# Seven half-width products in the down projections of tiles 0 to 2

## What was changed

For tiles 0 to 2 the down product is computed in blocks: the weight slice as 2x2 blocks (halves of the contraction by halves of the 256 output rows), the activations as 2x2 blocks (halves of the contraction by halves of the tokens), and seven products of blocks, each 16 matmuls of 256 tokens, in place of eight. The block sums of the weights are made by GpSimd in fp8 in the loop of tile 0 (`dsum`) and stored; those of the activations by VectorE in f16, three in steps 8 to 15 of the loop (`zt`), the fourth behind the loop's last product (`zt4`). ScalarE copies intermediate results out of PSUM, and VectorE adds them (`dy`, `dz`). The ring of gate and up weights goes from 4 slices to 3, the down weights are loaded in slices of 256 KB, half of tile 1's and 2's scalings move from the down stage into the next loop, two of four scalings of the next tile's input (`qz`) move behind the loop, and GpSimd scales the odd blocks of tile 3. The down products of tile 3 keep their eight.

```diff
@@ -492,14 +492,21 @@
                     yield "G", t, g, use()
             if t == 0 and i == 0:
                 for s in range(2):
-                    yield "ldn", 0, s, None
-                for s in range(2):
                     yield "lx", 0, s, None
+            if t == 0 and i < 4:
+                yield "da", 0, i, None
+            if t == 0:
+                yield "dsum", 0, i, None
+            if t == 1 and i == 4:
+                for w in range(4):
+                    yield "ldn", 0, w, None
             if i:
                 yield "hv", t, i - 1, None
             if t == 1 and i < 8:
                 yield "hz", 0, 2 * i, None
                 yield "hz", 0, 2 * i + 1, None
+            if t > 1 and i < 8:
+                yield "hz", t - 1, 8 + i, None
             if t:
                 yield "hr", t - 1, i, None
             if t + 1 < NT and 4 <= i < 8:
@@ -508,9 +515,11 @@
             if t + 1 < NT and 4 <= i < 8:
                 yield "qv", t + 1, i - 4, None
             yield "ha", t, i, None
+            if 0 < t <= SEVEN and i >= 8:
+                yield "zt", t - 1, i - 8, None
             if i == 15 and t:
                 yield "hv", t, i, None
-            s = 16 * t + i + 4
+            s = 16 * t + i + 3
             if s < 16 * NT:
                 yield "lgu", s // 16, s % 16, None
             if t + 1 < NT:
...
+                split = 0 < t <= SEVEN
+                if 11 + late <= i < 15 + late - 2 * split:
+                    yield "qz", t + 1, i - 11 - late + 2 * split, None
             if t and i == 15:
-                for j in range(4):
+                for j in range(2):
                     yield "ls", t - 1, j, None
+                for q in range(8 if t <= SEVEN else 0):
+                    yield "zt4", t - 1, q, None
+                for q in range(2 if t <= SEVEN and t + 1 < NT else 0):
+                    yield "qz", t + 1, q, None
+                for w in range(28 * (t - 1) + 4, 28 * (t - 1) + 8) if t < NT - 1 else ():
+                    yield "ldn", 0, w, None
...
+SEVEN = 3
+DOWN_ORDER = [(4 * n + j, a) for n in range(NT) for j in range(4)
+              for a in ((0, 4, 5, 1, 6, 7, 3) if n < SEVEN else (0, 1, 2, 3))]
...
+def down_seven(t, use):
+    n, last = t - 1, t == NT - 1
+    def scaled(a, b):
+        for q in range(a, b):
+            yield "hz", t, q, None
+        if last:
+            for q in range(a, b):
+                yield "hr", t, q, None
+    for j in range(4):
+        yield "dn", n, j, use()
+        if j == 0:
+            yield "ht", t, 0, None
+        yield "dm", n, j, None
+        for w in slices_behind(4 * n + j):
+            yield "ldn", 0, w, None
+        if j == 0:
+            yield "hb", t, 0, None
+        if j:
+            yield from results_done(n, j - 1, last)
+        yield "dy", n, j, None
+        if j < 3:
+            at = (0, 6, 11, 16) if last else (0, 3, 6, 8)
+            yield from scaled(at[j], at[j + 1])
+    if last:
+        for w in range(DOWN_FIRST[12] + 4, DOWN_FIRST[12] + 8):
+            yield "ldn", 0, w, None
+    yield from results_done(n, 3, last)
...
+def on_gpsimd(n, i):
+    return SEVEN == NT - 1 and n == NT - 1 and i % 2 == 1
...
+def down_product(e, k, n, i, c):
+    m, s = k.sem, 4 * n + i
+    u = USE[("dn", n, i)]
+    w = DOWN_FIRST[s] + c
+    b11, b21, b22, t3 = ((k.z2, 16 * h, t0, TW) for h, t0 in ((0, 0), (1, 0), (1, 256), (0, 256)))
+    t1, t2, t4 = ((x, 0, 0, 256) for x in (k.t1, k.t2, t4_of(k, n)))
+    z, k0, t0, step = (b11, t1, t2, b21, t3, b22, t4)[c]
+    low, high, left = bank(k, u, 1)[:, 0:256], bank(k, u, 0)[:, 256:512], bank(k, u, 0)[:, 0:256]
+    out = (low, high, low, left, low, high, low)[c]
+    wait_down_load(e, k, w)
+    if c > 1:
+        e.wait_ge(m["dsn"], 4 * s + (0, 0, 1, 2, 3, 2, 4)[c])
+    for q in range(16):
+        if i == 0 and q % 2 == 0:
+            if c in (0, 3, 5):
+                e.wait_ge(m["hr"], 16 * n + q // 2 + (1 if c == 0 else 9))
+            else:
+                e.wait_ge(m["zt"], 32 * n + (24 + q // 2 + 1 if c == 6 else 3 * (q // 2) + {1: 1, 4: 2, 2: 3}[c]))
+        o = (k0 + q) * step + t0
+        mm = e.matmul(out, down_slice(k, w)[:, q * 128:(q + 1) * 128], z[:, o:o + 256],
+                      start=c < 2 and q == 0, stop=q == 15, skip_group_check=True)
+    if c == 6:
+        mm.then_inc(m["full%d" % slot_of(u)], 1)
+    else:
+        mm.then_inc(m["dp"], 1)
...
+        if on_gpsimd(n, i):
+            return
         e.tensor_tensor(halves(p), halves(p), twice(k.sx[:, :]), ALU.mult)
     if what == "hr":
         e.drain()
+        if on_gpsimd(n, i):
+            e.wait_ge(m["hzp"], i // 2 + 1)
...
+    if what == "zt":
+        b11, b12, b21, b22 = (z_block(k, h, t0, i) for h, t0 in ((0, 0), (0, 1), (1, 0), (1, 1)))
+        t1, t2 = t_block(k.t1, i), t_block(k.t2, i)
+        if n == 0 and i == 0:
+            e.wait_ge(m["dss0"], 16 * 8)
+            e.wait_ge(m["dss1"], 16 * 8)
+        e.drain()
+        e.tensor_tensor(t1, b12, b11, ALU.subtract).then_inc(m["zt"], 1)
+        e.tensor_tensor(b12, b22, b12, ALU.subtract).then_inc(m["zt"], 1)
+        e.drain()
+        e.tensor_tensor(t2, b12, b11, ALU.add).then_inc(m["zt"], 1)
+    if what == "zt4":
+        if i == 0:
+            e.drain()
+            wait_full(e, k, USE[("U", n + 1, 15)])
+        e.tensor_tensor(t_block(t4_of(k, n), i), z_block(k, 1, 0, i), t_block(k.t2, i), ALU.subtract
+                        ).then_inc(m["zt"], 1)
+    if what == "dy":
+        s = 4 * n + i
+        y, td, u = k.gt[s % 2], k.td[n % 2], USE[("dn", n, i)]
+        e.wait_ge(m["dsn"], 4 * s + 4)
+        e.tensor_tensor(y[:, 768:1024], y[:, 768:1024], y[:, 512:768], ALU.add)
+        wait_full(e, k, u)
+        e.tensor_tensor(y[:, 0:TW], bank(k, u, 0), y[:, 0:TW], ALU.add)
+        e.drain()
+        e.tensor_tensor(y[:, 512:768], bank(k, u, 1)[:, 0:256], td[:, 0:256], ALU.mult
+                        ).then_inc(m["free%d" % slot_of(u)], 1)
+        e.tensor_tensor(y[:, 768:1024], y[:, 768:1024], td[:, 256:512], ALU.mult)
+        e.tensor_tensor(y[:, 0:TW], y[:, 0:TW], td[:, :], ALU.mult).then_inc(m["dyd"], 1)
+    if what == "dz":
+        s = 4 * n + i
+        y, sF, xF = k.gt[s % 2][:, :], s_pair(k, i), k.xF[:, (s % 2) * 1024:(s % 2) * 1024 + 1024]
+        e.wait_ge(m["sl%d" % i], 16 * (n + 1))
+        e.wait_ge(m["dsi"], s + 1)
+        e.tensor_tensor(sF, sF, y, ALU.mult)
+        e.wait_ge(m["xo%d" % (s % 2)], 16 * (s // 2 + 1))
+        e.drain()
+        e.tensor_tensor(xF, xF, sF, ALU.add).then_inc(m["fin"], 1)
...
+    if what in ("dn", "dm") and n < SEVEN:
+        s = 4 * n + i
+        y, u = k.gt[s % 2], USE[("dn", n, i)]
+        low, high = bank(k, u, 1)[:, 0:256], bank(k, u, 0)[:, 256:512]
+        if what == "dn":
+            if i < 2:
+                wait_free(e, k, USE[("U", n + 1, 14 + i)])
+            else:
+                e.wait_ge(m["fin"], s - 1)
+        for c, src, o in ((0, low, 0), (1, high, 512), (2, low, 256)) if what == "dn" else ((4, low, 768),):
+            e.wait_ge(m["dp"], products_done(s, c))
+            e.activation(y[:, o:o + 256], src, AF.Copy).then_inc(m["dsn"], 1)
+    if what == "dz":
+        y = k.gt[(4 * n + i) % 2][:, :]
+        e.wait_ge(m["dyd"], 4 * n + i + 1)
+        e.activation(y, y, AF.Silu).then_inc(m["dsi"], 1)
...
+def gpsimd_down_sum(e, k, j, c):
+    m = k.sem
+    a11, a12, a21, a22 = (k.dA[:, j * 8192 + a * 2048:j * 8192 + (a + 1) * 2048] for a in range(4))
+    s1, s2, s3, s4 = (k.dS[:, j % 2 * 8192 + a * 2048:j % 2 * 8192 + (a + 1) * 2048] for a in range(4))
+    if c == 0:
+        e.wait_ge(m["dal%d" % j], 16)
+        if j > 1:
+            e.wait_ge(m["dss%d" % (j % 2)], 16 * 4)
+    else:
+        e.drain()
+    out, x, y, op = ((s1, a21, a22, ALU.add), (s2, s1, a11, ALU.subtract), (s3, a11, a21, ALU.subtract),
+                     (s4, a12, s2, ALU.subtract))[c]
+    e.tensor_tensor(out, x, y, op, saturate=False).then_inc(m["dsd"], 1)
+    e.wait_ge(m["dsd"], 4 * j + c + 1)
+    e.dma_start(out=k.qdn[j, :, (4 + c) * 2048:(5 + c) * 2048], in_=out).then_inc(m["dss%d" % (j % 2)], 16)
...
-        k.gu = sb(st, "gu", [128, 4 * 4096], F8)
+        k.gu = sb(st, "gu", [128, 3 * 4096], F8)
...
+        with contextlib.ExitStack() as inner:
+            k.z2 = sb(inner, "z2", [128, 32 * TW], F16)
+            k.t1 = sb(inner, "t1", [128, 4096], F16)
+            k.t2 = sb(inner, "t2", [128, 4096], F16)
+        with contextlib.ExitStack() as inner:
+            k.dA = sb(inner, "dA", [128, 4 * 8192], F8)
+            k.dS = sb(inner, "dS", [128, 2 * 8192], F8)
+        sb(st, "region3", [128, 12 * 1024])
+        k.dnw = sb(st, "dnw", [128, 4 * 2048], F8)
...
+def down_slices(w):
+    r, c = w.shape
+    return w.reshape(2, r // 256, 128, c // 256, 2, 128).transpose(3, 2, 4, 0, 1, 5).reshape(c // 256, 128, -1)
...
```

(191 more changed lines are left out.)

35 lines of the change are left out of this document (12 added, 23 removed), and 4 rows, old and new, of the table SEMS.

## The program it belongs to

```python
x = hidden                            # (8, 2048, 1024), one sequence per core
xn = layernorm(x)
s = attention(xn)                     # a global and a local attention layer
def bitlinear(x, w):                  # w to {-1, 0, 1} * mean|w|, x to integers of -127..127 by rows
    return act_quant(x) @ weight_quant(w).T
h = silu(bitlinear(xn, w_gate)) * bitlinear(xn, w_up)     # (2048, 4096)
g = silu(bitlinear(h, w_down))                            # (2048, 1024)
out = x + s * g
```

## Where the time went without the edit

| what | value |
|---|---|
| device time, 3 runs | 2595.07, 2610.48, 2926.01 us |
| profiled execution, its own time | 2592.37 us |
| its span (slowest core; all cores 2581.1 to 2590.8) | 2590.8 us |
| TensorE busy | 2502.4 us, 97% |
| VectorE busy | 1717.6 us, 66% |
| ScalarE busy | 1105.3 us, 43% |
| GpSimd busy | 247.9 us, 10% |
| chain that ended last: TensorE | 78% |
| VectorE, two-input operation of 128x1024 in f32 | 1.22 us |
| VectorE, the same of 128x512 | 0.69 us |
| scaling of the next tile's input (L1828) and its rounding (L1830) | 1.22 and 0.69 us |

### Its profile

One profiled execution on the slowest core, in us unless ns is written; L12 is line 12 of the kernel. 1 busy time (PEld: TensorE's weight loads), 2 busy tenths in 40 slices (PEclk: granted clock), 3 DMA queues, 4 the chain that ended last, 5 costly groups with the idle time before them and its releaser, 6 DMA issues.

```text
span 2590.8 us, 41945 instructions; the slowest of 8 cores (2581.1 to 2590.8 us)
## 1 busy us (share of the span) xinstructions
PE 2502.4 (97%) x13948; PEld 1306.7 (50%) x13948; DVE 1717.6 (66%) x2042; ACT 1105.3 (43%) x1444; POOL 247.9 (10%) x227
## 2 busy tenths in 40 slices
PE   6998999999999999999999999999999999999999
PEld 2457644336764433477544334686444444444444
DVE  3565653565675368967854888777656886767665
ACT  2453443574354258733633777534423231321301
POOL 0024100003300000043000000340000000000000
PEclk8999999999999999999999999999999999999999
DMA  5435625434553543334265433334162224334124
GB/s 193 143 89 161 202 90 190 138 90 138 155 155 101 190 127 103 103 115 140 91 186 174 123 95 101 96 131 161 60 209 74 106 74 147 130 109 168 66 98 146
DMA packets 96928, 334.54 MB, mean 129 GB/s; under 512 B 14416, under 2 KB 27600, under 8 KB 83920
## 3 DMA queue, kind: packets, MB, share of 16 engines
q1 hardware_dynamic: 79152, 252.23, 31.4%
q0 software_dynamic: 11376, 41.42, 4.6%
q10 hardware_dynamic: 6192, 38.22, 4.4%
HBM read 273.10 MB, written 37.75 MB: 120 GB/s over the span
## 4 chain that ended last, share of the span: by engine, by line
PE 78%; DVE 8%; DVEq 6%; issue 4%; ACT 3%; DMA 2%; ACTq 0%; SPq 0%
PE ps L1697 15%; PE ps L993 11%; PE ps L932 11%; PE ps L1021 10%; PE ps L964 9%; PE ps L1095 8%; PE ps L1722 7%; PE ps L953 3%; PE ps L1031 2%; ACT P L1469 1%; DVEq L1851 1%; PE ps L978 1%; DVEq L1347 1%; DVEq L1359 1%; DVEq L1291 1%
## 5 line engine op out<-in xcount | busy, mean ns | idle before, releaser
L1697 PE MATMUL ps<-z,gu 128*128 128x512 f16 x2048 | 444.3, 379 | 3.2 <-DVE prod L1846 3.2
L1469 ACT ACTIVATE P<-ps,consts 128x1024 f32<-128x1024 f32 (+2 forms) x448 | 400.8, 945 | 69.8 <-PE ps L993 55.9
L993 PE MATMUL ps<-QA,K 64*64 64x512 f32 (+3 forms) x3968 | 365.9, 483 | 19.4 <-ACT P L1469 19.2
L1021 PE MATMUL ps<-P,V 64*64 64x512 f32 (+7 forms) x2880 | 357.5, 500 | 3.0 <-DVE QA L1256 2.3
L1697 PEld LDWEIGHTS ps<-z,gu 128*128 128x128 fp8e4 x2048 | 200.2, 98 | 246.3 <-issue 7.4
L1238 DVE TENSOR_TENSOR acc_t<-acc_t,P 128x1024 f32<-128x1024 f32 (+3 forms) x320 | 307.4, 961 | 16.2 <-ACT P L1469 0.5
L932 PE MATMUL ps<-X,wring 128*128 128x512 f32 x640 | 281.2, 598 | 8.8 <-ACT X L1414 8.8
L993 PEld LDWEIGHTS ps<-QA,K 64*64 64x64 f32 x3968 | 138.3, 132 | 233.1 <-issue 220.1
L1021 PEld LDWEIGHTS ps<-P,V 64*64 64x64 f32 (+1 forms) x2880 | 144.0, 134 | 189.7 <-issue 178.3
L964 PE MATMUL ps<-QA,wring 128*128 128x512 f32 x512 | 221.6, 593 | 0.0
L1095 PE MATMUL ps<-P,acc_t 128*128 128x256 f32 x864 | 202.8, 382 | 12.8 <-DVE P L1331 6.9
(11 more groups left out here) (188 smaller groups left out, 2821.8 us busy)
## 6 DMA issues: line engine op xcount, KB each, us to landing
wf<-wgu SPq DMA_DIRECT2D x128, 512.0 KB, 4.5
wring<-wsl SPq DMA_DIRECT2D x44, 1024.0 KB, 6.8
wring<-wsl ACTq DMA_DIRECT2D x36, 1024.0 KB, 5.8
wf<-wdn SPq DMA_DIRECT2D x64, 512.0 KB, 5.0
gu<-qgu SPq DMA_DIRECT2D x64, 512.0 KB, 3.3
QA<-rot SPq DMA_DIRECT2D x256, 64.0 KB, 2.0
dnw<-qdn SPq DMA_DIRECT2D x16, 1024.0 KB, 5.3
X<-xL SPq DMA_DIRECT2D x16, 512.0 KB, 10.7
```

Of the source, the lines that this page charges most:

```text
L993: mm = e.matmul(bank(k, u, h)[64 * a:64 * a + 64, q0:q0 + N], kt, q, start=True, stop=True)
L1021: mm = e.matmul(out[64 * h:64 * h + 64, q0:q0 + N], v, p_of(k, i)[rows, h * TW + q0:h * TW + q0 + N], start=i.opens and x == 0, stop=i.end ...
L1469: e.activation(queries(p_of(k, i), i), queries(slot(k, u), i), AF.Exp, bias=c_[:, 0:1], scale=0.125).then_inc(m["free%d" % slot_of(u)], 1)
L1697: mm = e.matmul(bank(k, u, b), k.gu[:, o:o + 128], z[:, kc * TW:(kc + 1) * TW], start=kc == 0, stop=kc == NC - 1)
```

## Measured

New time over old: 1.0111, so slower.

| | before | changed |
|---|---|---|
| median of the runs taken beside each other | 2602.78 us (4 runs) | 2636.93 us (4 runs) |
| lowest | 2591.13 us | 2617.27 us |
| ratio, 95% interval | | 1.0111 (1.0065 to 1.0157) |
| profiled execution, its time and its span | 2592.37, 2590.8 us | 2633.16, 2631.3 us |
| spans of its cores | 2581.1 to 2590.8 us | 2598.9 to 2631.3 us |

The kernel became slower by 1.1%, which is clear of the noise and within 2%.

The account below looks back on a forecast made before the run. The prediction took TensorE to bound the kernel. Its terms, -16 + 3 + 14 = +1, less 11 taken back for overlapping lateness and PSUM slots, gave -10 from 2602: 2592 us, range 2568 to 2616.

Parts of the forecast that it names:

- GpSimd's sums take 5.6 us each: GpSimd's 16 fp8 weight sums of 128x2048 in tile 0: estimated from 1395 ns for 512 elements, 90 us in all.
- The bound of 8 us: Strongest way to slower: GpSimd's sums take over 8 us each, holding back tile 0's rounding, to about 2625 us.
- About 1 us of wait in tile 2's down stage, with ScalarE's copies hidden: Tile 2's down stage: 1 us of TensorE wait from the scale chain; ScalarE's copies hide behind products of 1.8 us.
- 16 us saved by the matmuls: Down products of tiles 0 to 2: 768 matmuls (167.2 us) removed, 1,344 of 256 columns (151.2 us) added.
- The scale chain adds 14 us of wait: Down stages: next tile's scale chain loses its cover; TensorE waits 8 us for tile 0, 5 tile 1, 1 tile 2.
- 3 us of new wait in the second half of tile 1's loop: Second half of tile 1's loop: VectorE, busy 53.4 of 61 us, gets 10 us of sums; TensorE waits about 3 us.
- Taking back 11 us: Whole sum: 11 us deducted because the lateness overlaps and the three PSUM slots absorb part of it.

## Review

### Why the prediction was wrong: it priced GpSimd's work by whether it was in time, not by what it does to VectorE

The prediction said 2592 us, about 10 us faster; the changed kernel measured 2636.93 us beside 2602.78, a ratio of 1.0111. The main cause is GpSimd's arithmetic beside VectorE's. In tile 0's loop GpSimd sums weights in 16 instructions of about 4 us, and a VectorE operation that meets one while it needs two operands from SBUF, or rounds from SBUF to SBUF, stands until it ends: the scaling of the next input went from 1.22 to a mean of 1.76 us on core 0, single roundings of 0.69 us took 4.2 to 4.4. With the sums cut to 8 columns and all transfers kept, the part from the first gate product to the last product fell from 700.4 to 711.1 us on the eight cores to 687.2 to 691.8, where the kernel before has 684.8: some 16 of the 20 us (median core) that the change cost. With GpSimd's scalings of tile 3 back on VectorE as well, it took 682.2 to 684.8 us, and the whole loss was gone. The Trainium skill, "SBUF — State Buffer", section "SBUF: two separate sides", states that VectorE and GpSimd share a port pair that one instruction holds for its whole length while the other blocks, and that this goes for VectorE operations in a mode that uses both ports, or with two SBUF inputs while GpSimd's reads SBUF. This case's traces agree: 4.44 us for a maximum of 1.22 that met a sum of 3.84, and 1.23 us, unchanged, for a product with a PSUM operand that started within a sum.

Point by point:

- The prediction held that GpSimd's sums take 5.6 us each and cost nothing unless they take over 8. They took 3.8 to 4.9 us, 63 to 68 us in all on the eight cores, and were never too late in the changed kernel. The step that failed is that VectorE's durations were taken as independent of GpSimd. In the loops of tiles 0 and 1 the change cost 13 to 26 us (232.4 us became 245.5 to 258.1), where the prediction had 3, and with the sums cut to 8 columns 1 to 5 us of that were left. The bound of 8 us was wrong too: with each sum cut into eight pieces VectorE's maximum came back to a mean of 1.24 us, but a whole sum took 5.7 us, VectorE stood 25.6 us for the last one, and these loops took 261.1 to 268.7 us.
- About 1 us of wait in tile 2's down stage, with ScalarE's copies hidden. The stage took 60.7 to 62.0 us, 10 to 11 above the 51.1 that its products need without a wait (next point). Only a part of the miss is the same step: GpSimd's eight scalings made the rounding of tile 3 take 1.21 us for 0.69, VectorE came late to the results, ScalarE could not copy, and TensorE once waited 5.2 us. With the scalings on VectorE the stage took 56.7 to 58.7 us, and TensorE still waited 3.0 us for a copy, because ScalarE writes a result buffer only after VectorE is through with it. So the copies did not hide in any case, and some 6 us of wait and lower clock stand where the prediction had 1.
- 16 us saved by the matmuls. This was mis-sized, on the safe side. Where nothing waits, the matmul behind 48 of 256 columns started 5.24 us after the first of them, 0.109 each, so the 448 matmuls of a stage with its two short scale steps (2.2 us) need 51.1 us, by this estimate, for 57.4: 19 us saved over three stages. Tile 3's stage, whose products did not change, took 1.5 us less on core 0 (55.5 for 57.0), which the prediction did not have.
- The scale chain adds 14 us of wait: 8 in tile 0's stage, 5 in tile 1's, 1 in tile 2's. With GpSimd's arithmetic gone the three stages took 58.8, 53.7 to 55.4 and 56.8 to 58.4 us, that is 8, 3 to 4 and 6 to 7 us above 51.1, 16 to 19 in all. The total was near by luck, as tile 2's share was far too small. In tile 0's stage, which fits in size, TensorE first waits 4.0 us for a sum of activations, which VectorE makes late, and less for the scales. Part of the sum is no wait at all but matmuls at the lower clock behind a wait (granted clock 0.94 over tile 0's stage on core 0, 0.57 in the 4 us around the end of the wait of 5.2 us in tile 2's). The prediction had no term for this.
- 3 us of new wait in the second half of tile 1's loop. None: 58.14 of 61 us busy for 58.13. VectorE had 56.4 us of work there, and the f16 sums took the 0.42 us of the estimate.
- Taking back 11 us, since lateness overlaps and the PSUM slots absorb part. No row stood behind it, and nothing came back. Without it the prediction would have been about +1 us. With GpSimd's arithmetic taken out the change measures 0 to -3 us (682.2 to 684.8 for 684.8), but that nearness is luck: the saving was 3 us larger than forecast, the wait in tile 1's loop was absent, tile 3's stage became shorter, and the waits of the down stages were 2 to 5 us larger.

Why some cores lose 13 us and others 26 in the loops of tiles 0 and 1 stays open. It may be how GpSimd's sums fall against VectorE's long operations, which differs between the cores; no run isolated it. The waits for gate and up weights (0 to 3.0 us) differ as well. The attention ahead of the feed-forward part is not the cause of the loss: in a second profile of the unedited changed kernel its first gate product came at 1893.7 to 1899.9 us, and in the kernel before at 1892.2 to 1901.8.

### What to carry to other kernels

Before moving element work from VectorE to an idle GpSimd, list what VectorE does in the same stretch. Here some 65 us of GpSimd arithmetic beside operations with two SBUF operands, with the transfers that it needs, cost TensorE 13 to 26 us, and the same sums on a VectorE that was already busy for 82 of 126 us cost 7 to 14. Even so the change only came level: a reduction of TensorE's work by an eighth is worth what the waits around it leave. The chain that used to hide behind two whole products had, in the shorter stage, little more than the first product to hide behind, and the matmuls behind the longer waits ran at the lower clock.

### What the runs showed of the hardware that was not expected

- A VectorE operation from SBUF to SBUF that meets a GpSimd instruction is held for that instruction's rest, even a small one: a scale step of 128x4 took 2.19 us for its 0.2, a maximum of 128x1024 4.44 for 1.22. With one operand in PSUM it is not held: 90 such products took at most 1.23 us each. GpSimd was held far less: 3.8 us alone, up to 4.9 beside VectorE.
- GpSimd's sum of 128x2048 in fp8 took 3.82 us undisturbed, eight of 128x256 took 4.80: splitting frees VectorE (1.24 us for the maximum) and costs GpSimd a quarter.
- VectorE took 2.29 us for the same fp8 sum, and 0.42 us for 128x512 in f16.
- Matmuls of 256 columns keep the pace per column of those of 512 (0.109 and 0.218 us), with a weight load of 98 ns for each.
